# GpSimd's scatters of the second batch's token rows wait for a TensorE mark two groups of scatters back

### What does this kernel compute?

```python
def _L1_ffn_ref(hidden_states, gate_w, wg, wu, wd, sg, su, sd):
    x = hidden_states.reshape(-1, HID)                       # 2048 tokens, HID 256
    scores = jax.nn.sigmoid(x @ gate_w)                      # 32 experts
    topk_w, topk_i = jax.lax.top_k(scores, TOP_K)            # TOP_K 6
    topk_w = topk_w / (jnp.sum(topk_w, axis=-1, keepdims=True) + 1e-20)
    ...
    g = jnp.einsum('td,edf->tef', x, wg); u = jnp.einsum('td,edf->tef', x, wu)
    routed = jnp.einsum('tef,efd,te->td', jax.nn.silu(g) * u, wd, combine)
    shared = jax.nn.silu(hidden_states @ sg) * (hidden_states @ su) @ sd
    return routed + shared
```

### Which lines change?

`scatter_some` now keeps the newest TensorE marks of its last three calls in a list `behind`, and a scatter of the second batch waits for the oldest of them: at its place of the plan that is TensorE's mark of two calls earlier. The first batch's scatters are as before.

```diff
-                            scatter_singly=[lambda i=i: scatter(i, 1, () if part else (latest["PE"],))
+                            scatter_singly=[lambda i=i: scatter(i, 1, tuple(behind[0:1]) if part else (latest["PE"],))
                                             for i in range(t0 * TOP_K, (t0 + n) * TOP_K)])
@@
-            to_scatter = []
+            to_scatter, behind = [], []
@@
             def scatter_some(n):
+                behind.append(latest["PE"])
+                del behind[0:-3]
                 for part in to_scatter[0:n]:
                     part()
                 del to_scatter[0:n]
```

### What did one profiled run look like?

The page is one execution under the profiler, slowest core; times in us unless marked ns, Lnnn a source line. Parts: engine busy times, 40 slices in busy tenths (PEclk is TensorE's granted clock), DMA queues, the critical chain, the costliest instruction groups (busy, mean ns, idle before and its releaser), DMA issues.

```text
span 1605.5 us, 26501 instructions
## 1 busy us (share of the span) xinstructions
PE 1321.7 (82%) x9451; PEld 836.2 (52%) x9451; DVE 1041.5 (65%) x2748; ACT 872.0 (54%) x1245; POOL 681.9 (42%) x862
## 2 busy tenths in 40 slices
PE   6477847776889997799999999999998576888876
PEld 5243533333668785344445544444444435877765
DVE  6766787867543547787885777788782543444666
ACT  3588538785532342367875766676676212444540
POOL 7566155755110105222336524422375444555551
PEclk9699978998999998578999999898899687999998
DMA  2690000013211100000000000000044534555765
GB/s 91 236 347 1 1 0 1 1 66 106 75 37 46 37 20 28 1 1 1 2 1 2 1 1 2 2 1 1 22 155 162 201 115 140 168 176 180 244 211 216
DMA packets 69143, 124.40 MB, mean 77 GB/s; under 512 B 7318, under 2 KB 55190, under 8 KB 67992
## 3 DMA queue, kind: packets, MB, share of 16 engines
q1 hardware_dynamic: 56728, 85.99, 16.4%
q0 software_dynamic: 12288, 36.72, 6.2%
HBM read 60.29 MB, written 62.39 MB: 76 GB/s over the span
## 4 chain that ended last, share of the span: by engine, by line
PE 52%; DVE 24%; ACT 10%; issue 5%; POOL 4%; another core or an unknown queue 3%; DMA 2%; SPq 0%; POOLq 0%; DVEq 0%; ACTq 0%
PE psum L2473 9%; PE psum L2359 8%; PE psum L2448 7%; PE psum L2679 6%; DVE psum L3071 5%; PE psum L2578 4%; DVE probs L3091 4%; PE psum L2420 3%; PE psum L2702 3%; ACT probs L2804 3%; PE psum L2599 2%; PE psum L363 2%; PE psum L2462 2%; PE psum L2380 2%
## 5 line engine op out<-in xcount | busy, mean ns | idle before, releaser
L2802 ACT ACTIVATE probs<-psum,exp_shift 128x1024 f32<-128x1024 f32 (+1 forms) x320 | 324.9, 1030 | 136.1 <-PE psum L2448 132.8
L3071 DVE CUSTOM_DVE_ANT_0 psum<-psum,stage 128x512 f32<-128x512 f32 (+3 forms) x512 | 288.8, 616 | 65.9 <-PE psum L2420 65.4
L3728 POOL TENSOR_SCALAR_AFFINE_SELECT probs<-probs 128x512 f32<-128x512 f32 x192 | 140.8, 745 | 366.3 <-ACT probs L2802 264.0
L2448 PE MATMUL psum<-qt,kt 32*128 32x512 f32 (+5 forms) x1152 | 239.1, 449 | 48.0 <-ACT probs L2804 21.2
L3091 DVE TENSOR_TENSOR probs<-probs 128x1024 f32<-128x1024 f32 (+1 forms) x136 | 170.4, 1297 | 61.1 <-ACT probs L2804 60.8
L2448 PEld LDWEIGHTS psum<-qt,kt 32*128 32x128 f32 (+1 forms) x1152 | 105.7, 196 | 189.0 <-issue 78.9
L2420 PE MATMUL psum<-kt,qt 32*128 32x512 f32 (+3 forms) x768 | 187.6, 438 | 18.6 <-DVE neg_max L3071 12.5
L2473 PE MATMUL psum<-probs,v 128*32 128x256 f32 (+3 forms) x2048 | 174.9, 439 | 1.9 <-POOL probs L3728 1.9
L3799 POOL DMA_INDIRECT results<-sp_y,sp_row x128 | 125.4, 979 | 107.8 <-ACT sp_y L2863 48.1
L2804 ACT ACTIVATE probs<-psum 128x1024 f32<-128x1024 f32 (+1 forms) x160 | 140.4, 946 | 6.7 <-PE psum L2448 6.6
L3074 DVE TENSOR_REDUCE neg_max<-psum 128x1 f32<-128x256 f32 (+3 forms) x256 | 111.8, 483 | 45.3 <-PE psum L2420 44.6
(11 more groups left out here) (362 smaller groups left out, 2606.0 us busy)
## 6 DMA issues: line engine op xcount, KB each, us to landing
many_x<-blank SPq DMA_DIRECT2D x2, 10240.0 KB, 50.6
sp_xs<-many_x SPq DMA_DIRECT2D x64, 320.0 KB
sp_w<-in_sparse SPq DMA_DIRECT2D x8, 1280.0 KB, 7.9
x_turned<-results SPq DMA_DIRECT2D x8, 768.0 KB
sp_back<-results SPq DMA_DIRECT2D x8, 768.0 KB, 10.6
sorted_x<-blank SPq DMA_DIRECT2D x2, 1152.0 KB, 6.5
sorted_y<-y SPq DMA_DIRECT2D x18, 128.0 KB, 1.7
rows<-in_x SPq DMA_DIRECT2D x4, 512.0 KB, 7.1
```

What stands on the lines that cost most here:

```text
L2448: inst = pe.matmul(psum[:, base - early:base + QCH - q0], A.kt[rows, k_slot, key * P:(key + 1) * P], A.qt[rows, q_slot, c * QCH + q0 - ear ...
L2802: inst = act.activation(dst, view, ACT.Exp, bias=exp_shift[:, 0:1])
L3071: inst = dve.tensor_tensor_reduce(src, src, causal_bf[:, (4 - cols) * P:4 * P], -1.0, -MASKED, ALU.add, ALU.min, dst)
L3728: pool.affine_select(out=dst, in_=dst, compare_op=ALU.is_ge, fill=0.0, base=0, pattern=[[0, 4], [1, P]], channel_multiplier=-1).then_inc(p ...
```

### How long did it take before?

| | us |
|---|---|
| median of 3 runs | 1603.87 |
| lowest and highest of them | 1602.92, 1616.11 |
| the profiled execution, its own time | 1607.29 |
| its span on the core | 1605.5 |
| mean granted TensorE clock in it | 0.908 |

### Did it help?

The kernel now needs 0.6% less time.

The changed kernel takes 1597.04 us (median of 20 runs) where the kernel before takes 1607.78 us beside it (20 runs): a ratio of 0.994, 95% interval 0.992 to 0.996, so 10.7 us less between the medians, and 9.6 us by the ratio. Forecast were 1598.4 us and a gain of 5.5 us, from a median before of 1603.87. The profiled execution of the changed kernel has a span of 1587.6 us and an own time of 1589.34 us, 7.7 us under the median; its profile shows a good execution, not a typical one.

What follows compares the result with a forecast made beforehand. Stages with different limits set the end; here TensorE's marks, held during GpSimd's scatters, cost 40.2 us. Of 11.6 us won, 5.5 stay: 1607.29 - 5.5 = 1601.8, less 3.4 to the median, 1598.4 us; 8-in-10 range 1585 to 1610.

Steps and rivals of the forecast that it cites:

- The cause: Between attention and first pair: TensorE's finished marks are held, 40.2 us of waits, with one exception until GpSimd pauses.
- The first pause: GpSimd stops before scatter 11 at 1276.97; the `ranks` copy follows 3.63 us later, at 1280.60, gaining 7.9 us.
- The second hold: At ScalarE's SiLU: the wait for the up product is covered by work; ScalarE resumes at 1286.7, 11.6 us gained in all.
- GpSimd is behind TensorE and finds its marks there: Scatters 13 to 41, about 1287 to 1324: marks come one per 2.5 us, so only 0.3 us of short waits.
- the one hold of 12.8 us: Third hold, from 1313.8 at shared_down(3, 0): lasts to about 1327 while GpSimd issues ten more scatters.
- the gain at the first pair: Start of the first pair: 3.6 us earlier if the last marks are held, 14.7 if not; 5.5 taken.
- half of the early gain would be lost again: Of 11.6 us won in the first half, half goes to scatters GpSimd could not issue during earlier pauses.
- What waits behind: After the stretch: scatters end at 1336, delaying neither pair 0's results nor pair 8, covered by 23 us of products.
- The first (a pause releases nothing): Rival: GpSimd's pause does not release TensorE's marks; scatters end at 1343.9, 4.4 us lost, 1608.3 us; chance 0.20.
- The second (no holds at all): Rival: no marks held after the first release; first pair up to 26.7 us earlier, 1580 to 1588 us; chance 0.15.
- The rule of "DMA: Bandwidth & Descriptors": Counter-reading: DMA engines alternate between queue rows by packet, so scatters cause no 12 us hold and the change gains nothing.

Runs made afterwards that it cites:

- after_again: The changed kernel measured a second time, nothing altered: 1603.34 us, ratio 0.989 to the kernel before.
- part1_only: The changed kernel with the new waits only on part 1's 24 scatters, part 2's waiting for nothing: 1612.56 us, ratio 0.997 to the kernel before.
- pause_eight_long: The kernel before, with GpSimd clearing an unused array nine times ahead of every eighth second-batch scatter, no outside wait: 1594.06 us, ratio 0.988.
- drain_four: The kernel before, with every fourth second-batch scatter waiting until the one ahead has landed: 1608.32 us, ratio 0.996.
- newest_mark: The changed kernel with second-batch scatters waiting for TensorE's newest mark, not that of two calls earlier: 1604.51 us, ratio 0.992 to the kernel before.
- drain_eight: The kernel before, with every eighth second-batch scatter waiting until the one ahead has landed: 1596.19 us, ratio 0.988.
- short_rows: The kernel before, with second-batch scatters writing 256 of 1280 bytes per row into another array: 1619.31 us, ratio 1.001.
- drain_eight_all: The kernel before, with landing waits at every eighth second-batch scatter and at every fourth pair's results: 1601.84 us, ratio 0.9935.

### Why was the prediction right, and where its steps were off?

**The time** came within 1.4 us of the 1598.4 forecast, and part of that is luck: the kernel before took 1607.78 us beside it where I had started from 1603.87, and the gain was 10.7 us where I had 5.5.

**The cause** held. Marks of TensorE are held while GpSimd issues indirect DMAs in one row, and pauses let most of them out: taking all scatters out of the stretch, or pausing for some 2 us without regard to TensorE, takes the holds there away, and a fifth of the bytes does not. It is not the whole rule, since some marks come out while a row runs (1288.54 before, 1314.82 in the changed kernel).

**The first pause** came where it was put: the tenth scatter ended at 1275.61 + 0.96 = 1276.57 and GpSimd stopped. `ranks` followed 1.73 us later, where I took 3.63 and bounded it by 0.84. In two other profiles of waiting kernels it is 1.13 (after_again) and 1.23 us (part1_only); the held copy in pause_eight_long came after 1.58. This term was mis-sized by about 2 us; the 3.63 came from a row of 24 scatters, and ten are not near to that.

**The second hold** was covered by work, as said, but the gain at this SiLU is 15.2 us, not 11.6: 1282.55 - 1264.08 = 18.5 us after the first scatter, 33.7 before. The release gives 1.8 us of the difference. The rest is a misreading: I let the SiLU wait for the up product, and it needs only the gate product, which lasted 3.61 us where it was 3.62 before. The shorter idle time gave nothing back there. Scatter 13 does wait for the up product, until 1284.51.

**"GpSimd is behind TensorE and finds its marks there"** was wrong from about 1306 on. No pause came from 1284.51 to 1305.87, and part 2's first scatter followed at once, as said. But then a hold of a TensorE mark stopped GpSimd too: pauses of 1.36, 0.77, 1.21 and 2.18 us. The step that failed is the one hold of 12.8 us: I had GpSimd issue ten scatters through it and let the last marks wait for the end of the row. In place of that the waits stopped GpSimd at a held mark four more times, and the hold came in pieces of 6 us and less in the chain, three of which ended in these stops. The second profile, after_again, is nearer to what I wrote, with a last hold up to the end of the scatters and 10.1 us gained. So the gain at the first pair lies between 10.1 and 17.1 us in two profiles, inside my bounds of 3.6 to 14.7 for the one and above them for the other, and I took a value too near the low end. That half of the early gain would be lost again was wrong; in part1_only, without part 2's waits, nearly all of it was lost.

**What waits behind** was right for the changed kernel: the last scatter ended at 1334.18 (1334 to 1338 forecast), the results started at 1338.72, and the pairs ran 220.5 and 226.7 us where it was 223.7. drain_four shows that this cover is thin: there the last scatter ends 14.2 us later after the first one (84.3 against 70.1), the first pair starts 16.7 us earlier, and pair 8 waits 24.89 us.

**The rivals.** The first (a pause releases nothing) is refuted by `ranks` at 1278.30. The second (no holds at all) isn't what the change does, but newest_mark, drain_four, drain_eight and pause_eight_long bring it about in the stretch, to within 2.3 us, and show its price: in drain_eight 79.4 - 48.7 = 30.7 us are gained up to the first pair, and 239.3 - 223.7 = 15.6 of them go again in the pairs, the first of which share their time with the late scatters. The rule of "DMA: Bandwidth & Descriptors", section "Queues, rings and completion order", in the Trainium skill, which I set against the forecast, is about turns in the DMA engines; it does not account for the holds of 14.37 and 15.00 us in short_rows, in which these engines have shares of 0.07 and 0.06.

### What carries over to other kernels?

In this kernel GpSimd's rows of small indirect DMAs, issued back to back, held TensorE's marks for some 10 to 20 us, and the profile shows it only as a wait for an unknown releaser, with no compute engine and no DMA near full. Where a profile has such waits, look at what the issuing engine does at the start and at the end of the wait. Spread such DMAs, with a pause of some 2 us in every eighth place or with waits that tie them to the engine that is held, over the whole stretch: a pacing that stops early only moves the holds to the place where the rest is issued. And count the deadline of the last one, since every pause delays it.

### What was not expected of the hardware?

A hold seems to take a row of some length. Before, the first mark that was held was due after nine scatters (1264.63 to 1275.77). With rows of eight and pauses of 1.8 us and more, two profiles show no hold over 2.3 us up to the first pair, and a third (drain_eight_all) one of 6.25 us just ahead of it; rows of 17 to 48 went with holds of 5 to 20 us. But the changed kernel was held for 5 to 6 us at a time beside rows of three and six scatters, whose pauses were 0.77 to 2.18 us, so the row's length alone doesn't decide. Pauses of 0.70 us after every four scatters left holds of 3.34, 8.03 and 11.90 us.

A scatter is busy on GpSimd for 0.96 us, and the next one that waited for its landing started 1.79 us after that in quiet places (a DMA share of 0.24), 6.06 us after it while the DMA engines had a share of 0.81 (both in drain_four). The Trainium skill ("Perfetto Trace Analysis", section "DMA Instruction — SWDGE (GPSIMD)") says that the profile ends such an instruction when its descriptors are made and not when the data has moved; the trace agrees: the landing was awaited 1.79 us beyond that end. What holds the marks back inside the chip, no run here shows.
